# Raising the denominator to its floor on ScalarE, in two steps, in place of VectorE's maximum

## The chip, the cores and the metric

The kernel runs on one core of a Trainium2 chip. The metric is device time in microseconds (us), lower is better: the median of three runs of the kernel before is 617.07 us (617.06 to 617.1).

## The reference, cut to what matters

The reference applies two layers to `x` (4 batches, 512 positions, 512 channels, fp32). Each begins with the same kind of mixing over positions, which is the part that the change touches:

```
ek = exp(min(k, 30));  ekv = ek * v                       # k = v = the side input
nf, df = forward scans of ekv, ek with a decay;  nb, db = backward scans
euk = exp(min(u + k, 30))
num = nf + nb - ekv + euk * v
den = df + db - ek + euk
out = sigmoid(r) * (num / maximum(den, 1e-8)) * (0.8 + 0.2 * tf)
```

Layer 0 then runs a gated feed-forward network with FP4 weights (512 to 2 x 1408 to 512) and an RMS norm, layer 1 a layer norm with a routed spline lookup. Both add their result to `x`. What matters here is `maximum(den, 1e-8)`, once for each of 32 tiles.

## The kernel before, in words

**Work.** The mixing is cut into 32 steps (`steps`, lines 74 to 77): for each of the 4 batches, 4 channel blocks `m`, and the two layers `l`. A step `k` works on tiles of 128 channels x 512 positions in fp32. Four steps run ahead of the first batch (the prologue), then each of batches 0, 1 and 2 carries 8 steps and batch 3 the last 4.

**One step over the engines.** VectorE caps the side input (L1020); ScalarE takes its exponential (L582) and a scaled copy `vs` (L586); GpSimd multiplies them (L419). VectorE scans forward and backward (L1034, L1041). ScalarE writes exp(u + k) into one PSUM bank, `own_ps` (L595), and scales it there (L597). VectorE multiplies it with `vs` (L1050), adds the scans to it in place in the bank (`add_own`, L1058) and takes the maximum with the floor from the bank into `G` (`floor_under`, L1066). ScalarE makes a first guess of the reciprocal from the bits of `G` (`seed`, L602), GpSimd multiplies by it (L428, L430, after L426), ScalarE squares twice (L613), and VectorE multiplies the two factors in (L1074, L1086) and, in layer 0, the gate (L1095).

**Around it.** In each batch `b` an FFN loop runs over 11 pairs of tiles, `j` = 0 to 10. For each, TensorE makes gate and up products (L835 to L837), ScalarE takes tanh of the gate (`gate_tanh`, L770), VectorE makes silu (L1264) and the hidden tile (L1268), ScalarE rounds it to f16 (L788) and GpSimd keeps the rest (L532). Then come four row blocks `c` = 0 to 3 (`rows`) with the down projection, RMS norm, the mixing (ScalarE's tanh L706, VectorE L1188) and the layer norm.

**Order.** Each engine works through a queue written out by hand, in order. `SCAN_AT`, `WEIGH_AT` and `DIVIDE_AT` (lines 35 to 37) place the parts of a mixing step in the loop: in batches 0 to 2 VectorE's `add_own` and `floor_under` with ScalarE's `seed` lie at `j` = 0, 2, 4, 6, 8, 10 and in row blocks 0 and 1, and scans lie between them. In batch 3 they lie at `j` = 0, 3, 6, 9. Where a pair has both, ScalarE's order is L788, L582, L586, the seed L602, and then the tanh L770 of the next pair (`mix` and the loop, L751 to L797). In the row blocks the seed comes ahead of L582, L586 and the tanh L706 (L700 to L706). On GpSimd, `seeded` (L421 to L430) waits for the seed.

**Waits.** The next `own_exp` waits until the floor has been taken, since it overwrites the bank (L594). Each stage bumps a semaphore and the next waits for a constant.

Of the kernel before, what the change touches and what calls it, by code (L numbers as in the profile page):

```python
# [7 lines left out]
B, T, C = 4, 512, 512  # L8
P = 128
CT = C // P  # L10
# [47 lines left out]
def build_program(nc, xT, kT, x, cond, w0, w1, u0, u1, gu_pack, gu_scale, dn_pack, dn_scale,  # L58
                  gamma, beta, bases, slopes, oscale, out):
    f32, f16, bf16 = mybir.dt.float32, mybir.dt.float16, mybir.dt.bfloat16  # L60
    i32, u16 = mybir.dt.int32, mybir.dt.uint16
    ALU, ACT, AX = mybir.AluOpType, mybir.ActivationFunctionType, mybir.AxisListType.X
# [11 lines left out]
    steps = [(0, m, 0) for m in range(CT)]  # L74
# [13 lines left out]
    with ctx:  # L88
        def sb(name, shape, dt):
            return ctx.enter_context(nc.sbuf_tensor(name, shape, dt))  # L90

        def sem(name):
# [46 lines left out]
        cap = sb("cap", [P, 2, CT, B], f32)  # L139
        floor = sb("floor", [P, 2, CT, B], f32)  # L140
        wl = sb("wl", [P, 2, CT], f32)
        ul = sb("ul", [P, 2, CT], f32)
# [60 lines left out]
                 "own_exp_scaled edge_set forward_scanned backward_scanned own_value_ready "  # L203
                 "denominator_summed denominator_floored numerator_summed seed_ready denominator_seeded "
                 "numerator_seeded factor_squared first_factor_applied quotient_ready gate_tanh_ready "
# [353 lines left out]
        def _(a):  # L559
# [19 lines left out]
            def exponentials(n):  # L579
                b, m, _ = steps[first_of[n]]  # L580
                a.wait_ge(s["side_capped"], n + 1)
                a.activation(E[:, :], E[:, :], ACT.Exp).then_inc(s["exp_ready"], 1)  # L582
                if n >= 2:
                    a.wait_ge(s["own_value_ready"], last_of[n - 2] + 1)
                    a.wait_ge(s["exp_value_ready"], n - 1)
                a.activation(vs[:, n % 2, :], kbuf[:, n % 2, :], ACT.Copy, scale=sc[:, b:b + 1]).then_inc(s["value_scaled"], 1)  # L586

            def own_exp(k):

                b, m, l = steps[k]  # L590
                if not fresh[k]:
                    a.wait_ge(s["side_capped"], shares[k] + 1)
                if k >= 1:
                    a.wait_ge(s["denominator_floored"], k)  # L594
                a.activation(own_ps, kbuf[:, shares[k] % 2, :], ACT.Exp, bias=ul[:, l, m:m + 1]).then_inc(s["own_exp_ready"], 1)  # L595
                a.wait_ge(s["own_exp_ready"], k + 1)
                a.activation(own_ps, own_ps, ACT.Copy, scale=kappa[:, l, m, b:b + 1]).then_inc(s["own_exp_scaled"], 1)  # L597

            def seed(k):
                i = k % 2  # L600
                a.wait_ge(s["denominator_floored"], k + 1)
                a.activation(F[:, i, 0, :].bitcast(i32), G[:, i, 0, :].bitcast(i32), ACT.Copy, scale=-1.0, bias=SEED).then_inc(s["seed_ready"], 1)  # L602
# [23 lines left out]

            a.wait_ge(s["mixing_scales_ready"], 3)
            exponentials(0)
            own_exp(0)
            tanh_x(0, 0)  # L630
            scale_parts(0, gs_h, gu_a, 4096.0)
            exponentials(1)
            own_exp(1)
            seed(0)
            sign_carry(0)
            tanh_x(0, 1)
            squares(0)
            exponentials(2)
            own_exp(2)
            seed(1)  # L640
            sign_carry(1)
# [4 lines left out]
            squares(1)  # L646
            exponentials(3)
            own_exp(3)
            seed(2)
            sign_carry(2)  # L650
# [318 lines left out]
        def _(v):  # L969
# [90 lines left out]

            def floor_under(k):
                if k is not None:
                    b, m, l = steps[k]
                    i = k % 2
                    v.wait_ge(s["denominator_summed"], k + 1)
                    nc.vector.tensor_scalar(G[:, i, 0, :], own_ps, floor[:, l, m, b:b + 1], None, ALU.max).then_inc(s["denominator_floored"], 1)  # L1066

            def first_factor(k):
# [28 lines left out]
            def weigh_and_divide(w, r):  # L1097


                add_own(w)  # L1100
                first_factor(r)
                floor_under(w)
                second_factor(r)
                gate_input(r)
# [12 lines left out]
            v.wait_ge(s["decay_scale_ready"], 1)  # L1117
            flat = [t[:, :, :, :].rearrange("p l m b -> p (l m b)") for t in (decay, kappa, cap, floor)]
            link(nc.vector.tensor_tensor(decay[:, :, :, :].rearrange("p l m b -> p (l m) b"),
# [8 lines left out]
            nc.vector.tensor_scalar(flat[3], flat[1], 1e-8, None, ALU.mult).then_inc(s["mixing_scales_ready"], 1)  # L1128
            v.wait_ge(s["mixing_scales_ready"], 3)
            exponentials(0)  # L1130
# [4 lines left out]
            add_own(0)  # L1135
            floor_under(0)
            scans(1)
# [6 lines left out]
            add_own(1)  # L1144
            floor_under(1)
            products(0)
# [5 lines left out]
            add_own(2)  # L1152
            floor_under(2)
            products(1)
# [5 lines left out]
            add_own(3)  # L1160
            floor_under(3)
            for i in range(2, 5):
# [3 lines left out]
            def rows(t, first=True, second=True, third=True, mixes=(None, None, None, None), start=None):  # L1166
# [9 lines left out]
                add_own(w)  # L1176
                floor_under(w)
                if first:
# [244 lines left out]
```

## Time and profile before

| | us | share of span |
|---|---|---|
| median of the runs | 617.07 | |
| the profiled execution | 616.68 | |
| its span | 614.9 | |
| VectorE busy | 506.5 | 82% |
| TensorE matmul busy | 409.6 | 67% |
| GpSimd busy | 364.2 | 59% |
| ScalarE busy | 326.5 | 53% |

The profile is of one execution. Starts are counted from the start of the span. A share of busy time is an average over stages; which engine sets the pace of a stage is read from the waits in it.

### The profile page before, as it was taken

The page shows a single profiled execution, that of the slowest core. Times are in us where ns is not written, and L with a number is a line of the kernel's source. Part 1 is how long each engine was busy: PE and PEld are TensorE (multiplying, and loading weights), DVE is VectorE, ACT ScalarE, POOL GpSimd, SP SyncE. Part 2 cuts the span into 40 slices and gives each one's busy share as a digit, 9 for nine tenths or more (in the row PEclk, how much of TensorE's full clock was granted, in tenths as well). Part 3 has the DMA queues.
Part 4 walks back from the last instruction along what each step waited for, and adds up shares of the span by engine and source line. Part 5 has one row for each costly group of instructions (what it writes and reads, how often), then busy time and mean ns, then how long its engine had stood idle before and what let it go on. Part 6 is the DMA issues. An engine that isn't in the chain of part 4 may idle for free.

```text
span 614.9 us, 6121 instructions
## 1 busy us (share of the span) xinstructions
PE 409.6 (67%) x1866; PEld 183.8 (30%) x1878; DVE 506.5 (82%) x712; ACT 326.5 (53%) x628; POOL 364.2 (59%) x299
## 2 busy tenths in 40 slices
PE   0000156767779678879957896998678789997800
PEld 0000022323234234333423342434233334453500
DVE  3999858999998788999977889998867776676587
ACT  2654525455556667445477663646865433357505
POOL 2474777777775636847547377645664364435136
PEclk9999997898899789989998999899798889998555
DMA  7400020000051020000100200000000000040004
GB/s 256 182 18 17 1 86 2 16 18 17 18 202 56 1 86 17 19 17 19 34 17 1 85 19 17 28 24 19 19 0 18 18 0 1 3 174 0 1 1 104
DMA packets 14513, 25.06 MB, mean 41 GB/s; under 512 B 3152, under 2 KB 3344, under 8 KB 14480
## 3 DMA queue, kind: packets, MB, share of 16 engines
q1 hardware_dynamic: 13040, 24.62, 11.4%
q0 software_dynamic: 1440, 0.04, 0.7%
q8 instruction: 15, 0.25, 0.2%
q14 instruction: 18, 0.15, 0.1%
HBM read 20.42 MB, written 4.24 MB: 40 GB/s over the span
## 4 chain that ended last, share of the span: by engine, by line
DVE 43%; issue 21%; POOL 12%; ACT 10%; PE 8%; POOLq 0%; DVEq 0%; ACTq 0%
DVE F L1034 10%; DVE G L1041 6%; DVE F L1050 3%; DVE ps L1058 3%; DVE G L1066 3%; DVE Tg L1268 2%; DVE Tg L1264 2%; POOL EU L428 2%; POOL G L430 2%; POOL G L426 2%; PE ps L885 2%; DVE ps L1086 1%; DVE wg_lo L1010 1%; ACT Tg L770 1%; PE ps L940 1%
## 5 line engine op out<-in xcount | busy, mean ns | idle before, releaser
L835 PE MATMUL ps<-base_hi,wg_hi 128*128 128x512 f16 x352 | 142.8, 406 | 87.9 <-DVE Tg L1264 50.2
L836 PE MATMUL ps<-base_lo,wg_hi 128*128 128x512 f16 x352 | 142.7, 406 | 0.0
L837 PE MATMUL ps<-base_hi,wg_lo 128*128 128x512 f16 x352 | 142.1, 404 | 0.0
L532 POOL TENSOR_TENSOR h_lo<-Tg,h_hi 128x512 f16<-128x512 f32 x44 | 52.0, 1182 | 112.2 <-ACT h_hi L788 112.0
L788 ACT ACTIVATE h_hi<-Tg 128x512 f16<-128x512 f32 x44 | 27.6, 628 | 117.8 <-DVE Tg L1268 117.8
L938 PE MATMUL ps<-wd_hi,h_hi 128*128 128x512 f16 x176 | 69.4, 394 | 26.3 <-DVE xf L1188 21.2
L1041 DVE TENSOR_TENSOR_SCAN G<-ps,F 128x512 f32<-128x512 f32 x64 | 78.9, 1275 | 1.1
L835 PEld LDWEIGHTS ps<-base_hi,wg_hi 128*128 128x128 f16 x352 | 36.2, 103 | 144.8 <-DVE Tg L1264 61.5
L419 POOL TENSOR_TENSOR ekv<-E,vs 128x512 f32<-128x512 f32 x32 | 40.7, 1270 | 52.8 <-ACT E L582 34.3
L940 PE MATMUL ps<-wd_hi,h_lo 128*128 128x512 f16 x176 | 69.0, 392 | 0.6
L939 PE MATMUL ps<-wd_lo,h_hi 128*128 128x512 bf16 x164 | 64.5, 393 | 0.0
L837 PEld LDWEIGHTS ps<-base_hi,wg_lo 128*128 128x128 bf16 x352 | 36.4, 103 | 47.3 <-issue 10.4
L836 PEld LDWEIGHTS ps<-base_lo,wg_hi 128*128 128x128 f16 x352 | 36.2, 103 | 41.4 <-issue 8.7
L428 POOL TENSOR_TENSOR EU<-G,F 128x512 f32<-128x512 f32 x32 | 43.3, 1354 | 7.1 <-ACT F L602 7.1
L426 POOL TENSOR_TENSOR G<-G,F 128x512 f32<-128x512 f32 x32 | 42.2, 1319 | 4.7 <-DVE F L1050 4.7
L1034 DVE TENSOR_TENSOR_SCAN F<-ps,ekv 128x512 f32<-128x512 f32 x32 | 38.3, 1197 | 7.4 <-POOL ekv L419 7.4
L430 POOL TENSOR_TENSOR G<-G,F 128x512 f32<-128x512 f32 x32 | 44.2, 1382 | 0.0
L1264 DVE SCALAR_TENSOR_TENSOR Tg<-Tg,ps 128x512 f32<-128x512 f32 x44 | 29.6, 673 | 14.2 <-ACT Tg L770 14.1
L602 ACT ACTIVATE F<-G 128x512 int32<-128x512 int32 x32 | 20.1, 627 | 39.1 <-DVE G L1066 39.1
L1034 DVE TENSOR_TENSOR_SCAN F<-ps,E 128x512 f32<-128x512 f32 x32 | 38.9, 1215 | 1.5 <-ACT E L582 1.5
L1074 DVE SCALAR_TENSOR_TENSOR ps<-ps,G 128x512 f32<-128x512 f32 x32 | 22.2, 692 | 17.2 <-ACT ps L613 17.2
L613 ACT ACTIVATE ps<-EU 128x512 f32<-128x512 f32 x32 | 19.0, 595 | 30.4 <-POOL G L430 30.4
(169 smaller groups left out, 887.9 us busy)
## 6 DMA issues: line engine op xcount, KB each, us to landing
kbuf<-in_kT SPq DMA_DIRECT2D x32, 256.0 KB, 3.1
xTb<-in_xT SPq DMA_DIRECT2D x4, 1024.0 KB, 5.1
z<-in_x SPq DMA_DIRECT2D x4, 1024.0 KB, 9.4
out<-z SPq DMA_DIRECT2D x16, 256.0 KB, 2.6
h_lo<-in_gu_pack SPq DMA_DIRECT2D x1, 704.0 KB, 6.6
xf<-in_gu_scale SPq DMA_DIRECT2D x1, 704.0 KB, 7.8
z<-in_dn_pack SPq DMA_DIRECT2D x1, 640.0 KB, 11.4
h_hi<-in_dn_scale SPq DMA_DIRECT2D x1, 640.0 KB, 11.9
```

Source lines behind the costliest of these rows:

```text
L426: g.tensor_tensor(G[:, i, 1, :], G[:, i, 1, :], F[:, i, 1, :], ALU.add).then_inc(s["numerator_summed"], 1)
L428: g.tensor_tensor(EU[:, i, :], G[:, i, 0, :], F[:, i, 0, :], ALU.mult).then_inc(s["denominator_seeded"], 1)
L430: g.tensor_tensor(G[:, i, 1, :], G[:, i, 1, :], F[:, i, 0, :], ALU.mult).then_inc(s["numerator_seeded"], 1)
L532: g.tensor_tensor(h_lo[:, j, :], Tg[:, j % 2, :], h_hi[:, j, :], ALU.subtract).then_inc(s["hidden_low"], 1)
L835: nc.tensor.matmul(dst, wg_hi[:, m, cols], base_hi[:, m, :], start=(m == 0), stop=False)
L836: nc.tensor.matmul(dst, wg_hi[:, m, cols], base_lo[:, m, :], start=False, stop=False)
L837: return nc.tensor.matmul(dst, wg_lo[:, m, cols], base_hi[:, m, :], start=False, stop=(m == CT - 1))
L938: nc.tensor.matmul(dst, h_hi[:, j, rows], wd_hi[:, j, :], start=(j == 0), stop=False)
L939: nc.tensor.matmul(dst, h_hi[:, j, rows], wd_lo[:, j, :], start=False, stop=False)
L940: last = nc.tensor.matmul(dst, h_lo[:, j, rows], wd_hi[:, j, :], start=False, stop=(j == PAIRS - 1))
L1034: nc.vector.tensor_tensor_scan(F[:, i, dst, :], d.broadcast_to([P, T]), src[:, :], 0.0, ALU.mult, ALU.add).then_inc(s["forward_scanned"], 1)
L1041: nc.vector.tensor_tensor_scan(rev(G[:, i, dst, :]), d.broadcast_to([P, T]), rev(F[:, i, dst, :]), edge_ps[:, dst:dst + 1], ALU.mult, ALU. ...
```

## The change

ScalarE takes the floor now. From the bank it writes Relu(den - floor) into `G`, with a new per-channel table `under` (minus the floor) as bias, and then adds the floor back in place with Identity and the floor as bias. Both stand in `seed`, ahead of the guess. The next `own_exp` waits for the first of the two only. VectorE's maximum is gone from all 32 steps. VectorE makes `under` with one more small instruction at the start. In the prologue, `seed(k)` moves ahead of `own_exp(k + 1)` on ScalarE.

```diff
+        under = sb("under", [P, 2, CT, B], f32)
...
                 if k >= 1:
-                    a.wait_ge(s["denominator_floored"], k)
+                    a.wait_ge(s["denominator_lowered"], k)
...
             def seed(k):
+                b, m, l = steps[k]
                 i = k % 2
+                a.wait_ge(s["denominator_summed"], k + 1)
+                a.activation(G[:, i, 0, :], own_ps, ACT.Relu, bias=under[:, l, m, b:b + 1]).then_inc(s["denominator_lowered"], 1)
+                a.wait_ge(s["denominator_lowered"], k + 1)
+                a.activation(G[:, i, 0, :], G[:, i, 0, :], ACT.Identity, bias=floor[:, l, m, b:b + 1]).then_inc(s["denominator_floored"], 1)
                 a.wait_ge(s["denominator_floored"], k + 1)
                 a.activation(F[:, i, 0, :].bitcast(i32), G[:, i, 0, :].bitcast(i32), ACT.Copy, scale=-1.0, bias=SEED).then_inc(s["seed_ready"], 1)
...
             exponentials(1)
+            seed(0)
             own_exp(1)
-            seed(0)
...
-            def floor_under(k):
-                if k is not None:
-                    b, m, l = steps[k]
-                    i = k % 2
-                    v.wait_ge(s["denominator_summed"], k + 1)
-                    nc.vector.tensor_scalar(G[:, i, 0, :], own_ps, floor[:, l, m, b:b + 1], None, ALU.max).then_inc(s["denominator_floored"], 1)
...
                 add_own(w)
                 first_factor(r)
-                floor_under(w)
                 second_factor(r)
                 gate_input(r)
...
+            nc.vector.tensor_scalar(flat[4], flat[1], -1e-8, None, ALU.mult).then_inc(s["mixing_scales_ready"], 1)
```

## Rows read from the trace of the kernel before

**Rows 1.** The page, part 1: busy us, share of span, instructions.

```profile
PE 409.6 (67%) x1866; PEld 183.8 (30%) x1878; DVE 506.5 (82%) x712; ACT 326.5 (53%) x628; POOL 364.2 (59%) x299
```

**Rows 2.** The page, part 4: the chain that ended last, by engine.

```profile
DVE 43%; issue 21%; POOL 12%; ACT 10%; PE 8%; POOLq 0%; DVEq 0%; ACTq 0%
```

**Rows 3.** Groups by line: busy us, mean ns of one | idle before, releaser.

```profile
L1066 DVE TENSOR_SCALAR G<-ps,floor 128x512 f32<-128x512 f32 x32 | 23.9, 746 | 0.6
L586 ACT ACTIVATE vs<-kbuf,sc 128x512 f32<-128x512 f32 x32 | 22.6, 706 | 0.0
L595 ACT ACTIVATE ps<-kbuf,ul 128x512 f32<-128x512 f32 x32 | 21.7, 677 | 12.2 <-DVE G L1066 12.2
L613 ACT ACTIVATE ps<-EU 128x512 f32<-128x512 f32 x32 | 19.0, 595 | 30.4 <-POOL G L430 30.4
L698 ACT ACTIVATE xf<-xf,stat 128x512 f32<-128x512 f32 x15 | 12.2, 813 | 0.5
L562 ACT ACT_TABLE_LOAD x1 | 1.3, 1283 | 0.8 <-PEq L1413 0.8
```

**Rows 4.** Instructions in order, ScalarE and VectorE, batch 1, pair 2: start us, us.

```profile
245.91 0.71 ACT L586 ACTIVATE vs<-kbuf,sc 128x512 f32<-128x512 f32 x1
246.78 0.63 ACT L602 ACTIVATE F<-G 128x512 int32<-128x512 int32 x1 [0.15 <-DVE G L1066]
247.31 0.58 ACT L770 ACTIVATE Tg<-ps 128x512 f32<-128x512 f32 x1
...
244.74 0.75 DVE L1058 SCALAR_TENSOR_TENSOR ps<-ps,cap,G 128x512 f32<-128x512 f32 x1
...
247.92 0.69 DVE L1264 SCALAR_TENSOR_TENSOR Tg<-Tg,ps 128x512 f32<-128x512 f32 x1 [0.59 <-ACT Tg L770]
```

**Rows 5.** The same view, ScalarE, batch 0, pair 2.

```profile
119.15 0.63 ACT L602 ACTIVATE F<-G 128x512 int32<-128x512 int32 x1 [0.27 <-DVE G L1066]
```

**Rows 6.** The same view, VectorE and ScalarE, batch 1, row block 0.

```profile
306.53 0.75 DVE L1058 SCALAR_TENSOR_TENSOR ps<-ps,cap,G 128x512 f32<-128x512 f32 x1
...
308.10 0.63 ACT L602 ACTIVATE F<-G 128x512 int32<-128x512 int32 x1 [4.51 <-DVE G L1066]
```

**Rows 7.** The same view, VectorE and ScalarE, batch 1, pair 4.

```profile
261.73 0.74 DVE L1058 SCALAR_TENSOR_TENSOR ps<-ps,cap,G 128x512 f32<-128x512 f32 x1
...
263.75 0.63 ACT L602 ACTIVATE F<-G 128x512 int32<-128x512 int32 x1 [3.96 <-DVE G L1066]
```

**Rows 8.** The same view, VectorE, batch 1, pair 10.

```profile
297.96 0.69 DVE L1074 SCALAR_TENSOR_TENSOR ps<-ps,G 128x512 f32<-128x512 f32 x1
...
299.22 0.68 DVE L1086 SCALAR_TENSOR_TENSOR ps<-F,ps 128x512 f32<-128x512 f32 x1
```

**Rows 9.** The same view, VectorE and GpSimd, batch 1, pairs 2 to 4.

```profile
243.15 0.42 DVE L1020 TENSOR_SCALAR E<-kbuf 128x512 f32<-128x512 f32 x1
...
255.75 0.99 DVE L1020 TENSOR_SCALAR E<-kbuf 128x512 f32<-128x512 f32 x1
...
255.31 1.15 POOL L532 TENSOR_TENSOR h_lo<-Tg,h_hi 128x512 f16<-128x512 f32 x1
```

**Rows 10.** The same view, VectorE and GpSimd, the prologue.

```profile
10.88 0.17 DVE L1128 TENSOR_SCALAR floor<-kappa 128x32 f32<-128x32 f32 x1
...
88.34 1.22 DVE L1034 TENSOR_TENSOR_SCAN F<-ps,ekv 128x512 f32<-128x512 f32 x1 [6.57 <-POOL ekv L419]
...
69.41 1.44 POOL L428 TENSOR_TENSOR EU<-G,F 128x512 f32<-128x512 f32 x1 [0.85 <-ACT F L602]
```

**Rows 11.** The same view, ScalarE and GpSimd, batch 3, pair 9.

```profile
529.93 0.63 ACT L602 ACTIVATE F<-G 128x512 int32<-128x512 int32 x1 [0.83 <-DVE G L1066]
...
531.52 1.27 POOL L428 TENSOR_TENSOR EU<-G,F 128x512 f32<-128x512 f32 x1
```

**Rows 12.** The same view, VectorE, batch 0, pairs 2 and 3.

```profile
116.06 0.42 DVE L1010 TENSOR_SCALAR wg_lo<-wg_lo 128x1024 uint16<-128x1024 uint16 x1
...
121.63 1.43 DVE L1010 TENSOR_SCALAR wg_lo<-wg_lo 128x1024 uint16<-128x1024 uint16 x1
```

More of the change, by code:

```diff
@@ L203, in build_program @@
                  "own_exp_scaled edge_set forward_scanned backward_scanned own_value_ready "
-                 "denominator_summed denominator_floored numerator_summed seed_ready denominator_seeded "
+                 "denominator_summed denominator_lowered denominator_floored numerator_summed seed_ready denominator_seeded "
                  "numerator_seeded factor_squared first_factor_applied quotient_ready gate_tanh_ready "
@@ L625, in split_base @@
                     a.activation(base_hi[:, m, :], xTb[:, m, :], ACT.Copy).then_inc(s["input_high"], 1)
-            a.wait_ge(s["mixing_scales_ready"], 3)
+            a.wait_ge(s["mixing_scales_ready"], 4)
             exponentials(0)
@@ L638, in _ @@
             exponentials(2)
+            seed(1)
             own_exp(2)
-            seed(1)
             sign_carry(1)
@@ L647, in _ @@
             exponentials(3)
+            seed(2)
             own_exp(3)
-            seed(2)
             sign_carry(2)
@@ L1117, in _ @@
             v.wait_ge(s["decay_scale_ready"], 1)
-            flat = [t[:, :, :, :].rearrange("p l m b -> p (l m b)") for t in (decay, kappa, cap, floor)]
+            flat = [t[:, :, :, :].rearrange("p l m b -> p (l m b)") for t in (decay, kappa, cap, floor, under)]
             link(nc.vector.tensor_tensor(decay[:, :, :, :].rearrange("p l m b -> p (l m) b"),
@@ L1128, in _ @@
             nc.vector.tensor_scalar(flat[3], flat[1], 1e-8, None, ALU.mult).then_inc(s["mixing_scales_ready"], 1)
-            v.wait_ge(s["mixing_scales_ready"], 3)
+            nc.vector.tensor_scalar(flat[4], flat[1], -1e-8, None, ALU.mult).then_inc(s["mixing_scales_ready"], 1)
+            v.wait_ge(s["mixing_scales_ready"], 4)
             exponentials(0)
@@ L1135, in _ @@
             add_own(0)
-            floor_under(0)
             scans(1)
@@ L1144, in _ @@
             add_own(1)
-            floor_under(1)
             products(0)
@@ L1152, in _ @@
             add_own(2)
-            floor_under(2)
             products(1)
@@ L1160, in _ @@
             add_own(3)
-            floor_under(3)
             for i in range(2, 5):
@@ L1176, in rows @@
                 add_own(w)
-                floor_under(w)
                 if first:
```

## The prediction, made before the changed kernel was run

> **What bounds the kernel now.** I read the page first, then the chain of waits in order of time, then the instructions of each engine in order, stretch by stretch, and last the groups by line for the durations. The page says that VectorE is the fullest engine (82%) and that ScalarE has room (53%) [rows 1], and the chain that ended last runs through VectorE for 43% of the span and through ScalarE for 10% [rows 2]. From that alone the change looks like a gift: 32 instructions of 746 ns leave the full engine [rows 3]. The reader should then ask of each of the 32 places what is late just behind it. Batch 1, pair 2 is the pattern [rows 4]: ScalarE finishes `vs`, stands idle 0.15 us for VectorE's maximum, makes the seed, and only then takes the tanh of the next gate, because its queue has that order. VectorE is out of work and idle for 0.59 us, and what releases its L1264 is that tanh. So behind the maximum it is not VectorE's own work that is late but the row seed, tanh, L1264. VectorE is the bound in the scans between these places, and the maximum does not lie there.
>
> **The price of the pair.** Added are 32 Relu and 32 Identity activations of 128x512 fp32 with a per-channel bias. No row shows the Relu. L595, an activation with a per-channel bias, takes 677 ns, and L613, the same shapes of operand with constants only, 595 [rows 3], so a bias table costs 82 ns. I take 0.67 us for the Relu (L595's row is the nearest: it too has the bank on one side). Identity from SBUF to SBUF is nearest to L586, 706 ns, with one table. Each is followed by an instruction that waits for it; a seed follows its releaser by 0.04 us at most (L1058 ends at 307.28 in [rows 6] and I let the Relu start at 307.32), and I take 0.03 behind an instruction of the same engine. From the start of the Relu to the start of the seed: 0.67 + 0.03 + 0.706 + 0.03 = 1.435 us. Bounds: without any cost of the tables, 0.595 + 0.595 = 1.19; with L698's 813 ns (two tables) for Identity and 0.75 for the Relu, 1.62.
>
> The Trainium skill ("ScalarE: Activation LUTs", What ACT_TABLE_LOAD costs) gives an activation with one pointer operand 280 ns + 0.833 ns per element, 706 ns at 512. L586's row agrees to the nanosecond; by it the pair with its waits would cost 1.47 us and not 1.435, 0.7 us more over the 20 places counted below. The same page's rules for kernel authors say to use VectorE, not ScalarE, for relu, max and add. Its reason (16-bit modes) does not hold for this fp32 tile, but its direction is what the rows say: 746 ns there against 1.37 us of two instructions here.
>
> **Where the pair lies on the path, place by place.** At each the new seed starts at (start of the Relu) + 1.435. Start of the Relu is the later of two: the bank is ready (end of L1058 + 0.04), or ScalarE is free. Back-to-back activations start 0.10 us before the end of the one before (tanh at 247.31, seed ends 247.41 in [rows 4]).
>
> (a) Pairs 2, 6, 8 of batches 1 and 2, six places. ScalarE is free at 245.91 + 0.71 - 0.10 = 246.52, the bank since 245.49; the seed started at 246.78, so the old gap is 0.26. Each place costs 1.435 - 0.26 = 1.175 [rows 4]: 7.05.
> (b) Pairs 2, 4, 6 of batch 0, three places. The idle 0.27 before the seed puts the free moment at 119.15 - 0.27 - 0.10 = 118.78, an old gap of 0.37 [rows 5]: 3 x 1.065 = 3.20.
> (c) Row blocks 0 and 1 of batches 0 to 2, six places, pair 0 of batch 0 and the last step of the prologue: ScalarE has been idle, the Relu starts behind L1058 where the maximum did. Old gap 308.10 - 307.32 = 0.78 [rows 6]; each costs 0.655. In the row blocks L582, L586 and the tanh L706 stand behind the seed, and VectorE (block 0) or GpSimd's product (block 1) waits for them. In the prologue GpSimd waits 0.85 us for the seed at 69.41, then works without a pause until the product for which VectorE stands idle 6.57 us [rows 10]. 8 x 0.655 = 5.24. Pair 8 of batch 0 is as these within 0.02: 0.64.
> (d) Pair 4 of batches 1 and 2: here L1074 stood between L1058 and the maximum, the old gap is 263.75 - 262.51 = 1.24 [rows 7]: 2 x 0.2 = 0.40.
> (e) Pair 10 of batches 0 to 2: no tanh follows, VectorE goes on to scans by itself. L1086 starts at 299.22; without the maximum it starts behind L1074 at 297.96 + 0.69 + 0.03 = 298.68 [rows 8]: 3 x -0.54 = -1.62. These are the only places where the removed work was on the path of its own engine.
> (f) Pair 4 of batches 1 and 2: VectorE's cap L1020 takes 0.99 us at 255.75 while GpSimd subtracts until 256.46, and 0.42 where GpSimd is idle [rows 9]. VectorE arrives 1.2 us later, GpSimd does not (its long selection ends when it did), so the stretch goes: 2 x -0.57 = -1.14.
> (g) One more 32-element instruction at the start, 0.17 us long and overlapping [rows 10]: +0.1.
>
> **At nothing.** Pair 0 of batches 1 and 2: the tanh of the next pair comes ahead of it, VectorE waits for a product of GpSimd, and the pair fills idle ScalarE time. In batch 3, GpSimd's chain carries the time and comes to its seeded product later than the seed: at pair 9 the new seed starts at 529.93 + 0.655 = 530.59 and ends at 531.22, the product starts at 531.52 [rows 11]. That cover of 0.3 us is the thinnest of the three; where it is gone, the place costs what it is short by. The other three steps of the prologue: the seed stands ahead of the next `own_exp` now, so it comes earlier than it did or as early, and `own_exp`, 1.2 us later at most, has slack. The semaphore of the bank costs nothing: its setter is ahead in the same queue.
>
> **Sum.** 7.05 + 3.20 + 5.24 + 0.64 + 0.40 - 1.62 - 1.14 + 0.1 = 13.87 us over 20 places that cost. The profiled execution has 616.68 us (span 614.9 and 1.78 around it), 0.39 below the median; the sum is added to either, 630.5 and, for the median, 617.07 + 13.9 = 631.0 us. The bounds of the pair move it by 20 x (1.19 - 1.435) = -4.9 and 20 x (1.62 - 1.435) = +3.7: 626.1 to 634.7.
>
> **Rivals.**
> 1. VectorE's relief decides (faster). Place: the idle of L1264. If ScalarE could take the pair in idle time at the 20 places, each would give back the maximum's 0.66 us of VectorE's queue: 617.07 - 13.2 = 604. VectorE's 82% speaks for it [rows 1]. It needs at least 1.4 us of slack between the bank and the tanh; the idle with the tanh as releaser [rows 4] says there is none. 4%.
> 2. Delayed VectorE work escapes GpSimd and runs faster, as in (f), more widely. In batch 0 the unpacking L1010 takes 1.43 us beside GpSimd and 0.42 apart from it [rows 12]. If it and its product escaped in half of four odd pairs, some 4 us come back: 627. Against it, GpSimd's own work there is long, and most of a shift by 1.07 us still falls beside it. 12%, of which 3 points lie so low that no change can be told.
> 3. The thin covers of batch 3 and of pair 0 fail, because the pair is dearer than I think or the seed arrives behind the product: 6 places by up to 0.6 us, with the high end of the pair: 636. 11%.
> 4. Relu is not in the function set that is loaded. The trace has one load of 1283 ns for Exp, Tanh, Square, Copy, Identity and Sign [rows 3]; two loads at 20 places would be 51 us: 682. 2%. The Trainium skill (same page, Table sets) has relu in every set; by that rule nothing is loaded.
>
> My forecast has 71%. A measurement of this kernel tells 0.2% (1.2 us) from no change. Faster 4%, same 3%, slower 93%. The range is the bounds of the pair and the middle of rivals 2 and 3: 625.5 to 635.5 us.
>
> **What would show it.** L1066 gone; Relu 0.67 and Identity 0.71 us each; from the bank to the seed 1.44 us; VectorE's idle before L1264 in batch 1, pair 2, up from 0.59 us by the place's 1.175 and the maximum's share of the queue, to about 2.3; batch 1 longer by about 4 us and batch 3 by none; VectorE's busy time down by 23.9, ScalarE's up by 44. Wrong would be: a time under 625, batch 3 longer by over 1 us, a second table load, or a GpSimd product L428 that waits for the seed in batches 1 to 3 at places where it did not.

## The result, and the profile after

The changed kernel takes 633.64 us (median of 4 runs, 633.49 to 633.83), the kernel before 617.09 beside it (617.06 to 617.27): a ratio of 1.0271, 95% interval 1.0259 to 1.0283. It is 16.6 us slower, where 13.9 was forecast; the time lies in the range and under the rival with the thin covers (636). The profiled execution has 633.83 us, its span is 632.1 (before 616.68 and 614.9), so the two traces are 17.2 us apart and the medians 16.6. What follows reads the traces, and "late" is always against the trace of the kernel before.

Busy time and the chain that ended last, of the kernel after (answers [rows 1] and [rows 2]):

```profile
PE 418.5 (66%) x1866; PEld 184.8 (29%) x1878; DVE 486.1 (77%) x681; ACT 368.9 (58%) x692; POOL 363.4 (57%) x299
DVE 37%; issue 19%; ACT 17%; POOL 13%; PE 7%; POOLq 0%; DVEq 0%; ACTq 0%
```

VectorE has 20.4 us less to do and ScalarE 42.4 more, where 23.9 and 44 were forecast: those were sums of single durations, and neighbours on one engine overlap (the maximum takes 0.75 us at 23.18, and the next instruction starts at 23.85). VectorE's share of the chain fell by 6 points and ScalarE's rose by 7, while the whole became longer. The groups by line (columns as in [rows 3]):

```profile
L604 ACT ACTIVATE G<-ps,under 128x512 f32<-128x512 f32 x32 | 21.6, 676 | 30.6 <-DVE ps L1064 30.5
L606 ACT ACTIVATE G<-G,floor 128x512 f32<-128x512 f32 x32 | 23.1, 722 | 1.0
L608 ACT ACTIVATE F<-G 128x512 int32<-128x512 int32 x32 | 20.2, 630 | 1.0
L563 ACT ACT_TABLE_LOAD x1 | 1.3, 1283 | 0.8 <-PEq L1407 0.8
```

Relu is L604, Identity L606, the seed L608. There is still one table load, so Relu costs no reloading.

Batch 1, pair 2, ScalarE and then VectorE, answers [rows 4] (start us, us, engine, line):

```profile
255.20 0.71 ACT L587 ACTIVATE vs<-kbuf,sc 128x512 f32<-128x512 f32 x1
255.81 0.67 ACT L604 ACTIVATE G<-ps,under 128x512 f32<-128x512 f32 x1
256.51 0.72 ACT L606 ACTIVATE G<-G,floor 128x512 f32<-128x512 f32 x1
257.26 0.63 ACT L608 ACTIVATE F<-G 128x512 int32<-128x512 int32 x1
257.80 0.58 ACT L776 ACTIVATE Tg<-ps 128x512 f32<-128x512 f32 x1
...
255.41 0.69 DVE L1085 SCALAR_TENSOR_TENSOR q<-F,ps 128x512 f32<-128x512 f32 x1
258.41 0.69 DVE L1258 SCALAR_TENSOR_TENSOR Tg<-Tg,ps 128x512 f32<-128x512 f32 x1 [2.31 <-ACT Tg L776]
```

ScalarE has no pause at all between `vs` and the tanh, and VectorE, done with L1085 at 256.10, stands idle 2.31 us for that tanh (0.59 before). The gap between VectorE's L1085 and its silu product grew by what the maximum left and by what the pair added. Summed over the kernel, in the table of waits (us in all, times, longest), this wait of VectorE reads, in the kernel before and in the one after:

```profile
DVE Tg L1264 <- ACT Tg L770: 14.1, 17, 1.4
```

```profile
DVE Tg L1258 <- ACT Tg L776: 38.7, 17, 3.6
```

17 times in both, 24.6 us more: VectorE lost 20.4 us of work and got more than that back in this one wait.

**Where the 17.2 us lie.** For each place, how much later VectorE's silu product (L1264 before, L1258 after) starts in the trace of after, less what it was late at the place before:

| place | predicted | measured |
|---|---|---|
| start (an input's transfer, 8.11 and 8.53) | 0 | +0.42 |
| `under` and the prologue | +0.76 | +1.05 |
| batch 0, pair 0 | +0.66 | +0.69 |
| batch 0, pair 1 | 0 | +1.40 |
| batch 0, pairs 2, 4, 6 | 3 x 1.07 | +1.09, +1.08, +1.09 |
| batch 0, pairs 3, 5, 7 | 0 | +0.13, +0.14, +0.15 |
| batch 0, pairs 8 and 9 | +0.64, 0 | +0.66, +0.56 |
| batch 0, pair 10 and row blocks | +0.77 | +0.84 |
| batches 1 and 2 each, pair 0 | 0 | 0 |
| batches 1 and 2 each, pairs 2, 6, 8 | 3 x 1.175 | 3 x 1.20 |
| batches 1 and 2 each, pair 4 | -0.37 | -0.35 and -0.32 |
| batches 1 and 2 each, pair 10 and row blocks | +0.77 | +0.85 |
| batch 3 | 0 | 0 |
| sum | 13.9 | 17.5 |

Behind batch 3's loop 0.5 us of these 17.5 is regained, in the wait for TensorE's last products. TensorE's granted clock was 0.89 of 2.4 GHz in the 8 us ahead of them, against 0.84 before, and stood at 0.50 (1.2 GHz) behind in both; whether that is the reason is not shown. The spans end 17.2 us apart.

### The profile page after: what moved, and what is told of

It is laid out like the page before. It is cut to its first block, busy times and chain, and to the rows that moved or that the text cites. A ratio compares the mean times of both kernels' runs of the same rounds, so it can differ in the third digit from the quotient of the medians.

```text
span 632.1 us, 6154 instructions
## 1 busy us (share of the span) xinstructions
PE 418.5 (66%) x1866; PEld 184.8 (29%) x1878; DVE 486.1 (77%) x681; ACT 368.9 (58%) x692; POOL 363.4 (57%) x299
## 4 chain that ended last, share of the span: by engine, by line
DVE 37%; issue 19%; ACT 17%; POOL 13%; PE 7%; POOLq 0%; DVEq 0%; ACTq 0%
DVE F L1040 9%; DVE G L1047 6%; DVE F L1056 3%; ACT G L606 2%; DVE Tg L1262 2%; ACT G L604 2%; ACT E L583 2%; POOL EU L429 2%; POOL G L431 2%; ACT vs L587 2%; DVE Tg L1258 2%; PE ps L891 2%; POOL G L427 2%; DVE ps L1064 2%; DVE ps L1085 1%
## 5 line engine op out<-in xcount | busy, mean ns | idle before, releaser
L841 PE MATMUL ps<-base_hi,wg_hi 128*128 128x512 f16 x352 | 144.9, 412 | 96.6 <-DVE Tg L1258 57.5
L842 PE MATMUL ps<-base_lo,wg_hi 128*128 128x512 f16 x352 | 144.5, 411 | 0.0
L843 PE MATMUL ps<-base_hi,wg_lo 128*128 128x512 f16 x352 | 143.7, 408 | 0.0
L533 POOL TENSOR_TENSOR h_lo<-Tg,h_hi 128x512 f16<-128x512 f32 x44 | 53.8, 1223 | 124.9 <-ACT h_hi L794 124.6
L944 PE MATMUL ps<-wd_hi,h_hi 128*128 128x512 f16 x176 | 70.9, 403 | 24.1 <-DVE xf L1182 19.5
L946 PE MATMUL ps<-wd_hi,h_lo 128*128 128x512 f16 x176 | 70.8, 402 | 0.6
L945 PE MATMUL ps<-wd_lo,h_hi 128*128 128x512 bf16 x164 | 66.1, 403 | 0.0
L1258 DVE SCALAR_TENSOR_TENSOR Tg<-Tg,ps 128x512 f32<-128x512 f32 x44 | 29.6, 673 | 38.8 <-ACT Tg L776 38.7
L427 POOL TENSOR_TENSOR G<-G,F 128x512 f32<-128x512 f32 x32 | 42.2, 1318 | 4.7 <-DVE F L1056 4.7
L431 POOL TENSOR_TENSOR G<-G,F 128x512 f32<-128x512 f32 x32 | 43.1, 1346 | 0.0
L604 ACT ACTIVATE G<-ps,under 128x512 f32<-128x512 f32 x32 | 21.6, 676 | 30.6 <-DVE ps L1064 30.5
L944 PEld LDWEIGHTS ps<-wd_hi,h_hi 128*128 128x128 f16 x176 | 18.0, 102 | 50.1 <-DVE xf L1182 21.6
```

What stands on the lines that cost most here:

```text
L427: g.tensor_tensor(G[:, i, 1, :], G[:, i, 1, :], F[:, i, 1, :], ALU.add).then_inc(s["numerator_summed"], 1)
L431: g.tensor_tensor(G[:, i, 1, :], G[:, i, 1, :], F[:, i, 0, :], ALU.mult).then_inc(s["numerator_seeded"], 1)
L533: g.tensor_tensor(h_lo[:, j, :], Tg[:, j % 2, :], h_hi[:, j, :], ALU.subtract).then_inc(s["hidden_low"], 1)
L841: nc.tensor.matmul(dst, wg_hi[:, m, cols], base_hi[:, m, :], start=(m == 0), stop=False)
L842: nc.tensor.matmul(dst, wg_hi[:, m, cols], base_lo[:, m, :], start=False, stop=False)
L843: return nc.tensor.matmul(dst, wg_lo[:, m, cols], base_hi[:, m, :], start=False, stop=(m == CT - 1))
```

## The experiments

All are ratios to the kernel before, timed beside it on the same chip, with 95% intervals.

### The pair in one stage at a time

Four kernels have the pair (Relu and Identity) in some steps only and keep the maximum on VectorE in the others; they differ in one list (steps 0 to 3 are the prologue, 4 to 11 batch 0, 12 to 27 batches 1 and 2, 28 to 31 batch 3). Only the first of them keeps the prologue's new order; all four keep the instruction that makes `under`.

```diff
+    ON = [0, 1, 2, 3]
...
-                a.wait_ge(s["denominator_summed"], k + 1)
-                a.activation(G[:, i, 0, :], own_ps, ACT.Relu, bias=under[:, l, m, b:b + 1]).then_inc(s["denominator_lowered"], 1)
+                if k in ON:
+                    a.wait_ge(s["denominator_summed"], k + 1)
+                    a.activation(G[:, i, 0, :], own_ps, ACT.Relu, bias=under[:, l, m, b:b + 1]).then_inc(s["denominator_lowered"], 1)
...
+                else:
+                    a.wait_ge(s["denominator_kept"], kept_to[k])
...
+                if k is not None and k not in ON:
+                    v.wait_ge(s["denominator_summed"], k + 1)
+                    nc.vector.tensor_scalar(G[:, i, 0, :], own_ps, floor[:, l, m, b:b + 1], None, ALU.max).then_inc(s["denominator_kept"], 1)
```

> The pair on ScalarE in the four prologue steps only, VectorE's maximum in the other 28. Path theory (the cost is at single places, read from where L1264 shifts): two places of 0.69 us, less 0.4 that GpSimd gains, so +1.0 us, 618.1. Load theory (each of 32 steps costs its share of the 16.55): +2.1, 619.2.

> The pair in the eight steps of batch 0 only. Path theory with contention: seven places where the seed is late (0.69, three of 1.09, 0.66, two of 0.69), 0.54 back at pair 10, and 2.3 us by which VectorE's 16-bit unpacking is stretched beside GpSimd: +7.8, 624.9. Path theory without the stretch as a true cost: +5.4, 622.5. Load theory: +4.1, 621.2.

> The pair in the sixteen steps of batches 1 and 2 only. Path theory: 4.1 us a batch, +8.2, 625.3. Load theory: +8.3, the same, so this run tests only that the parts add up.

> The pair in the last four steps only. Path theory: GpSimd's chain covers the seed, +0.1 at most, 617.2. Load theory: +2.1, 619.2. If GpSimd's seeded product (L428) waits for the seed, the thin-cover rival holds after all.

Measured:

| pair in | us | ratio | less before |
|---|---|---|---|
| prologue | 618.19 | 1.0017 (1.0007 to 1.0026) | +1.1 |
| batch 0 | 625.03 | 1.0128 (1.0111 to 1.0145) | +7.9 |
| batches 1 and 2 | 625.41 | 1.0137 (1.0120 to 1.0154) | +8.3 |
| batch 3 | 617.67 | 1.0008 (0.9998 to 1.0018) | +0.6 |

A cost that went with the number of instructions added would be about 2, 4, 8 and 2 us. Batch 0 pays twice its share, with the same increments in its trace as in the table above (0.68, 1.39, 1.08, 0.14, 1.08, 0.13, 1.09, 0.14, 0.66, 0.56, 0.85). Batch 3's interval includes no change, and its trace shows none that lasts within the batch: it is 0.29 us late from its start on, and 0.2 later still in TensorE's last products behind the loop. The four sum to 17.9 us, in which `under` (0.1 us) is counted four times, and the whole change costs 16.6; with intervals of about 0.6 us on each of the first and last and 1 on each of the two large ones, I can't say that these differ. What the parts do show is which places pay.

### Does VectorE's relief buy anything: the Relu alone

This kernel leaves out adding the floor back.

```diff
                 a.wait_ge(s["denominator_lowered"], k + 1)
-                a.activation(G[:, i, 0, :], G[:, i, 0, :], ACT.Identity, bias=floor[:, l, m, b:b + 1]).then_inc(s["denominator_floored"], 1)
-                a.wait_ge(s["denominator_floored"], k + 1)
```

> The changed kernel without the Identity: the floor is not added back, the guess reads max(den - floor, 0). The seed then starts 0.72 us behind the start of the Relu in place of 1.47. Path theory: the 20 places and the prologue's extra one give back 0.75 us each, about 15.8, and some of the stretch: 617 to 618.5, about as before, though VectorE has lost 24 us of work. If VectorE's relief were worth anything on the path, it would lie well under 617, at 605 or less.

Measured: 615.94 us, ratio 0.9981 (0.9971 to 0.9991), just below the range expected. The busy times of its page, and its ScalarE in batch 1, pair 2:

```profile
PE 413.2 (67%) x1866; PEld 184.2 (30%) x1878; DVE 486.3 (79%) x681; ACT 346.6 (56%) x660; POOL 364.1 (59%) x299
```

```profile
246.22 0.67 ACT L604 ACTIVATE G<-ps,under 128x512 f32<-128x512 f32 x1
246.91 0.63 ACT L606 ACTIVATE F<-G 128x512 int32<-128x512 int32 x1
```

VectorE is relieved of as much as in the kernel after (486.3 us busy), ScalarE needs only 0.69 us from the start of the Relu to the seed, and the kernel gains 1.2 us. At pairs 2, 6 and 8 of batches 1 and 2 even this one instruction costs 0.45 us a place (0.69 less the old gap of 0.26), and at pairs 2, 4 and 6 of batch 0 0.33; pair 4 and the row blocks give it back. So the 1.2 us is a net figure. With the 3.7 us that the Relu costs at these nine places put back, everything that got faster is worth 4.9 us, a part of it VectorE's unpacking in batch 0 and not relief. That is far from the 13 us of the first rival and from the 20 us of work that VectorE lost: the relief is worth little in this order of work, and what makes the change slow is ScalarE's length between bank and seed.

### One more instruction at each place

Here the floor is added back twice.

```diff
-                a.wait_ge(s["denominator_floored"], k + 1)
+                a.wait_ge(s["denominator_floored"], 2 * k + 1)
+                a.activation(G[:, i, 0, :], G[:, i, 0, :], ACT.Identity, bias=floor[:, l, m, b:b + 1]).then_inc(s["denominator_floored"], 1)
+                a.wait_ge(s["denominator_floored"], 2 * k + 2)
```

> The changed kernel with the Identity done twice (the floor is added back twice), so a third activation of 0.72 us with its wait 0.75. Path theory: 21 places x 0.75 = +15.8 over 633.6, and the covers that were thin give way (pair 0 of batches 1 and 2, pair 9 of batch 3, pair 10): up to 5 more. 649 to 654. Load theory (24 us of ScalarE work, half of it felt as before): 633.6 + 0.5 x 24 = 645.

Measured: 646.96 us, ratio 1.0484 (1.0466 to 1.0501), 13.3 us over the kernel after, less than the 649 to 654 expected, and by the number alone nearer to the 645 of the load theory. The places decide between the two. At a place on the path the third instruction costs what the model says (1.95 us at pair 2 of batch 1 against 1.20, 1.83 to 1.85 against 1.09 in batch 0), and at pair 0 of batches 1 and 2 it still costs nothing. Batch 3's cover gives way, as I had expected: GpSimd's seeded product now waits 0.19 and 0.52 us for the seed, and the batch costs 0.8 us. What I had not expected are the odd pairs of batch 0. Each of the five gives back, against the kernel after, the 0.75 us that the third instruction costs at the even pair ahead of it, 3.8 us together, and that is what the sum lacks. Pairs 3, 5 and 7 cost 0.13 to 0.15 us each in the kernel after and give back 0.61 here. At pair 3 the unpacking of weights, L1010 of the kernel before, takes 0.80 us here and 1.43 there [rows 12]. This is the escape that my second rival described, and it came with 1.84 us more lateness a place, not with 1.09.

### What the unpacking of batch 0 costs: GpSimd made light

Pair 1 of batch 0 costs 1.40 us although the change does nothing there. VectorE and then GpSimd before:

```profile
103.35 0.97 DVE L1010 TENSOR_SCALAR wg_lo<-wg_lo 128x1024 uint16<-128x1024 uint16 x1
...
105.92 1.48 DVE L1010 TENSOR_SCALAR wg_lo<-wg_lo 128x1024 uint16<-128x1024 uint16 x1
107.44 1.53 DVE L1013 TENSOR_TENSOR wg_hi<-wg_lo,h_hi 128x1024 f16<-128x1024 f16 x1
...
107.08 1.33 POOL L532 TENSOR_TENSOR h_lo<-Tg,h_hi 128x512 f16<-128x512 f32 x1
```

VectorE and then GpSimd after:

```profile
105.51 1.50 DVE L1016 TENSOR_SCALAR wg_lo<-wg_lo 128x1024 uint16<-128x1024 uint16 x1
107.05 1.65 DVE L1019 TENSOR_TENSOR wg_hi<-wg_lo,h_hi 128x1024 f16<-128x1024 f16 x1
108.61 1.37 DVE L1016 TENSOR_SCALAR wg_lo<-wg_lo 128x1024 uint16<-128x1024 uint16 x1
110.02 2.50 DVE L1019 TENSOR_TENSOR wg_hi<-wg_lo,h_hi 128x1024 f16<-128x1024 f16 x1
...
109.67 2.30 POOL L465 TENSOR_TENSOR wg_lo<-wg_lo,xf 128x1024 bf16<-128x1024 f16 x1
```

The same two shapes take 0.97 or 1.50 and 1.53 or 2.50 us, and the four instructions 5.62 us before and 7.02 after: the whole 1.40. The last product starts 0.35 us behind a GpSimd product of the same size and is done 0.55 us behind its end (112.52 and 111.97). Before, it started during a shorter GpSimd instruction, L532, and was done 0.56 us behind the end of that one (108.97 and 108.41). The other three stand the same way to GpSimd, in both kernels: each is done 0.28 or 0.56 us behind the end of the GpSimd instruction during which it started. So the time of such a VectorE instruction is set by which GpSimd instruction it meets, and how early. To test that GpSimd's product of 128x1024 counts here, it is cut down to 128x32 in the kernel before and in the one with the pair in batch 0. These two kernels leave out most low parts of batch 0's unpacked weights:

```diff
                         for i in unpack_with(j):
-                            low_product(i)
+                            low_product(i, 8)
```

> The kernel before, but GpSimd's share of the unpacking in batch 0 (L464, 12 of the 17 tiles) works on 8 of up to 512 or 256 columns, so that most low parts of those weights stay codes. Only the reference point for the next run. GpSimd is off the path there, but VectorE's 16-bit instructions stop stretching where they stood beside L464: 2 to 6 us under the kernel before.

> The same lightening with the pair in the eight steps of batch 0 (as in p_batch0, which was 7.9 us over the kernel before). Contention theory: of those 7.9, 2.3 to 2.4 are unpacking instructions of VectorE that were stretched beside GpSimd; with L464 gone the pair should cost 5.5 to 6.3 over light_max. Rival: the 2.4 come with the pair itself (a slower write of ScalarE, a wait that I misread), then 7.9 again.

Measured: 613.64 us with the maximum (0.9946, 0.9928 to 0.9963) and 619.10 with the pair in batch 0 (1.0030, 1.0018 to 1.0042). The pair costs 5.5 us between them and 7.9 in p_batch0. VectorE and GpSimd in pair 1, the second of its two tiles, with the pair and light work:

```profile
105.16 0.41 DVE L1026 TENSOR_SCALAR wg_lo<-wg_lo 128x1024 uint16<-128x1024 uint16 x1
105.61 0.69 DVE L1029 TENSOR_TENSOR wg_hi<-wg_lo,h_hi 128x1024 f16<-128x1024 f16 x1
...
105.31 0.36 POOL L469 TENSOR_TENSOR wg_lo<-wg_lo,xf 128x32 bf16<-128x32 f16 x1 [0.63 <-DVE wg_hi L1029]
```

and with the pair in batch 0 and the full work:

```profile
107.30 1.38 DVE L1025 TENSOR_SCALAR wg_lo<-wg_lo 128x1024 uint16<-128x1024 uint16 x1
108.71 2.49 DVE L1028 TENSOR_TENSOR wg_hi<-wg_lo,h_hi 128x1024 f16<-128x1024 f16 x1
```

0.41 and 0.69 us against 1.38 and 2.49. With light work pair 1 gives back 0.53 us where it cost 1.39 with the full work, pairs 3, 5 and 7 cost 0.02 each and not 0.14, and the even ones 1.09 as before. These two differences, 1.9 and 0.4, are 2.3 of the 2.5 us that the pair costs less, so that much hangs on this product of GpSimd, by its own length and by the time at which it lets GpSimd come to the instructions behind it; the couple doesn't part the two. Pair 9 doesn't hang on it: it costs 0.53 with light work too. Its L1016 runs beside GpSimd's reciprocal products (L427 to L431), which the light kernels keep, and takes 1.32 us in the kernel after, 0.77 before, 0.89 and 0.33 in the light couple.

### The order changed: the tanh ahead of the pair

My reading says that the tanh's place behind the seed makes the pair dear. In the FFN loop the tanh of the next gate is put ahead of it, once in the kernel after and once in the kernel before:

```diff
+                if weigh is not None and between is not None:
+                    between()
                 if weigh is not None and i < PAIRS:
                     seed(weigh)
...
-                    mix(b, j)
-                    if not early and j + 1 < PAIRS:
+                    mix(b, j, (lambda: gate_tanh(b, j + 1)) if ahead else None)
+                    if rest and not ahead:
                         gate_tanh(b, j + 1)
```

> The changed kernel with ScalarE's tanh of the next gate ahead of the pair and the seed in the FFN pairs; nothing else is changed. Path theory: the places in pairs 0 to 8 cost nothing any more (7.2 + 4.6 + 0.4), the idle that VectorE had there before goes too (about 9), and so does the maximum's 0.66 at 13 places, which is on VectorE's path only now: about 606, under both kernels. If it is ScalarE's load or the pair's own cost, no more than a few us come back: 630.

> The same order in the kernel before, with VectorE's maximum. Path theory: the idle of 0.6 to 1.1 us before L1264 goes at 13 places, about 10 us: 607 to 609. It stays above the pair's kernel with this order by what the maximum costs VectorE at 13 places (8 us), less what the pair still costs in the row blocks and the prologue (about 5).

Measured: 605.70 us with the pair (ratio 0.9816, 0.9800 to 0.9833), 603.93 with the maximum (0.9787, 0.9770 to 0.9803). The same edit is worth 27.9 us to the kernel after and 13.2 to the kernel before. I expected 607 to 609 of the maximum, above the kernel with the pair, and missed twice. I held that with the tanh out of the way VectorE's queue, and so the maximum in it, would set the pace. And I counted only the idle time at 13 places, about 10 us; batch 0's pairs 3, 5 and 7 give back 0.55 to 0.57 us each besides (the unpacking takes 0.87 us at pair 3, not 1.43), and pair 4 of batches 1 and 2 1.1 us each where the idle was 0.59. VectorE and then ScalarE in batch 1, pair 2, with the maximum:

```profile
240.15 0.74 DVE L1070 TENSOR_SCALAR G<-ps,floor 128x512 f32<-128x512 f32 x1
...
241.41 0.68 DVE L1268 SCALAR_TENSOR_TENSOR Tg<-Tg,ps 128x512 f32<-128x512 f32 x1
...
240.68 0.57 ACT L772 ACTIVATE Tg<-ps 128x512 f32<-128x512 f32 x1
241.16 0.62 ACT L602 ACTIVATE F<-G 128x512 int32<-128x512 int32 x1
```

and VectorE with the pair:

```profile
240.96 0.69 DVE L1077 SCALAR_TENSOR_TENSOR ps<-ps,G 128x512 f32<-128x512 f32 x1
241.69 0.69 DVE L1089 SCALAR_TENSOR_TENSOR q<-F,ps 128x512 f32<-128x512 f32 x1
242.70 0.69 DVE L1262 SCALAR_TENSOR_TENSOR Tg<-Tg,ps 128x512 f32<-128x512 f32 x1 [0.32 <-ACT Tg L778]
```

With the maximum VectorE has no idle time ahead of L1268, and the tanh ended at 241.25, 0.16 us before it starts: the two chains, VectorE's with the maximum and ScalarE's row L790, L582, L586, L772, end almost together. Without the maximum VectorE is done earlier and waits for the tanh (0.32 us; 6.0 us in 13 places, against 1.4 us in 2). The 0.66 us that leave VectorE's queue bring 0.12 us at pairs 2, 6 and 8, because ScalarE's row is next. From pair 10 over the row blocks, where the order is still the old one, the pair costs 0.85 to 0.87 us a batch, and that keeps it behind.

### The same in the row blocks

```diff
-                if first and mixes[1] is not None:
-                    seed(mixes[1])
                 if first and mixes[3] is not None:
                     exponentials(shares[mixes[3]])
                 if first:
                     a.wait_ge(s["x1_ready"], t + 1)
                     a.activation(y_bank(c), z[:, t, :], ACT.Tanh, scale=0.5).then_inc(s["x1_tanh_ready"], 1)
+                    if mixes[1] is not None:
+                        seed(mixes[1])
```

> The kernel before with both orders: the gate tanh ahead of the seed in the pairs, and in the row blocks the exponential, the copy and the tanh L706 ahead of the seed. Path theory: over tanh_first_max (603.9), row block 0 gains 1.0 us and row block 1 up to 2.7 (GpSimd's product starts when ScalarE's copy ends, which now is made in its idle time): 3 to 3.7 us a batch, 593 to 596.

> The same with the pair on ScalarE. In the row blocks the pair is then behind the tanh and off the path, and the maximum's 0.66 us leaves VectorE ahead of its L1181, so the pair gains in the row blocks what it lost: 591 to 595, level with or a little under both_first_max. If it stays 1.8 us or more over it, as with the first order alone, the pair costs time that does not come from the row blocks: 595 to 598.

Measured: 594.36 us with the maximum (0.9632, 0.9615 to 0.9650), 594.17 with the pair (0.9630, 0.9613 to 0.9647), both within the times expected. Row block 0 of batch 1 with the pair, ScalarE and VectorE:

```profile
294.71 0.60 ACT L710 ACTIVATE ps<-z 128x512 f32<-128x512 f32 x1 [0.74 <-DVE z L1179]
295.24 0.67 ACT L604 ACTIVATE G<-ps,under 128x512 f32<-128x512 f32 x1
...
295.34 0.69 DVE L1186 SCALAR_TENSOR_TENSOR xf<-ps,xf 128x512 f32<-128x512 f32 x1 [0.67 <-ACT ps L710]
```

The mixing's tanh starts as soon as VectorE's `z` is there, and the Relu stands behind it. In that order the pair is no worse than the maximum. Against what I had expected, it gains nothing in the row blocks: from pair 10 over the blocks it still costs 0.15 to 0.18 us a batch, where it cost 0.85. The 0.99 us that it is late when batch 0 begins comes back in the pairs (0.12 to 0.14 at pairs 2, 6 and 8, 0.41 to 0.42 at pair 4 of batches 1 and 2). Either kernel is 22.8 to 23.0 us faster than the kernel before, so the best version found owes its time to the order, and the engine that takes the floor no longer matters to it.

## Why the prediction was right or wrong

**The main reading was right.** Behind the maximum the row seed, tanh, L1264 was late, not VectorE's own work. The forecast of 1.175 us for pairs 2, 6, 8 measured 1.20, 1.065 for pairs 2, 4, 6 of batch 0 measured 1.08 to 1.09, pair 4 of batches 1 and 2 gave back 0.35 (0.37 forecast), the idle before the silu product came to 2.31 us, and pair 0 and batch 3 added nothing. The first rival (VectorE's relief, 604 us) fell in two ways: by 16.6 us of loss, and by the kernel with the Relu alone, which has all of the relief and gained 1.2 us. The third (thin covers, 636) came near in its time and not in its mechanism: no GpSimd product waits for its seed in batch 3. The fourth (table loads) fell with the one load in the trace. Batch 3's product, the thinnest cover, still starts behind its seed:

```profile
548.18 0.63 ACT L608 ACTIVATE F<-G 128x512 int32<-128x512 int32 x1
...
549.09 1.27 POOL L429 TENSOR_TENSOR EU<-G,F 128x512 f32<-128x512 f32 x1
```

0.28 us of cover are left (seed's end at 548.81), where 0.30 was forecast [rows 11]. It took a third instruction to use it up.

**The size of the pair was short by 0.035 us.** From Relu to seed the trace has 1.45 us in batch 1, pair 2 and 1.47 in the mean of the places on the path: Relu 676 ns and Identity 722, not 670 and 706. Over 20 places that is 0.7 us. The price by the Trainium skill ("ScalarE: Activation LUTs", What ACT_TABLE_LOAD costs), 1.47 us with its waits, was the nearer of the two in its sum; the Relu came out under its 706 ns and Identity over it.

**The term for the unpacking of batch 0 was missing, and rival 2 had its sign wrong.** The sum held nothing for the odd pairs; the rival said that VectorE, 1.07 us later, would escape GpSimd and give back 4 us. Measured: 1.40 us lost at pair 1, 0.56 at pair 9, 0.42 at pairs 3, 5 and 7 together, 2.4 in all; with GpSimd's unpacking product light the places but pair 9 cost 2.3 us less, and pair 9's part is the same kind of stretch beside other GpSimd products. I had written that "most of a shift by 1.07 us still falls beside it", which was true, and taken the result for nothing, which was not: what counts is how much is left of the GpSimd instruction that VectorE meets, and 0.69 us more at pair 0 made it meet a longer one at pair 1. The escape does come in the kernel with one more instruction. For the cap in (f), where I had looked at the two ends in the trace, it came out as forecast:

```profile
264.58 1.17 POOL L533 TENSOR_TENSOR h_lo<-Tg,h_hi 128x512 f16<-128x512 f32 x1
...
266.24 0.42 DVE L1026 TENSOR_SCALAR E<-kbuf 128x512 f32<-128x512 f32 x1
```

0.42 us instead of 0.99 [rows 9]; GpSimd was done at 265.75.

**"The other three steps of the prologue" at nothing was wrong.** I followed the seeds, which do come earlier, and gave `own_exp` slack, but not what stands behind both in ScalarE's queue. The third step, ScalarE and VectorE, before:

```profile
55.30 0.69 ACT L595 ACTIVATE ps<-kbuf,ul 128x512 f32<-128x512 f32 x1 [8.58 <-DVE G L1066]
57.12 1.04 ACT L577 ACTIVATE wg_lo<-wg_lo 128x1024 uint16<-128x1024 uint16 x1
...
64.40 0.70 DVE L1074 SCALAR_TENSOR_TENSOR ps<-ps,G 128x512 f32<-128x512 f32 x1 [2.75 <-ACT ps L613]
```

and after:

```profile
55.01 0.69 ACT L604 ACTIVATE G<-ps,under 128x512 f32<-128x512 f32 x1 [7.79 <-DVE ps L1064]
58.32 1.05 ACT L578 ACTIVATE wg_lo<-wg_lo 128x1024 uint16<-128x1024 uint16 x1
...
65.59 0.70 DVE L1073 SCALAR_TENSOR_TENSOR ps<-ps,G 128x512 f32<-128x512 f32 x1 [3.60 <-ACT ps L619]
```

From L577 on ScalarE works without a pause to the squares (L613) for which VectorE waits, so its 1.20 us of lateness arrive whole: 0.50 from the start and `under`, and 0.69 of the pair, the price of the places in (c). VectorE's own queue in the prologue runs beside GpSimd, too, before:

```profile
35.83 2.12 DVE L1010 TENSOR_SCALAR wg_lo<-wg_lo 128x1024 uint16<-128x1024 uint16 x1
...
34.57 3.09 POOL L458 TENSOR_TENSOR xf<-xf,h_hi 128x1536 bf16<-128x1536 f16 x1
```

and after:

```profile
35.53 2.91 DVE L1016 TENSOR_SCALAR wg_lo<-wg_lo 128x1024 uint16<-128x1024 uint16 x1
...
35.06 3.09 POOL L459 TENSOR_TENSOR xf<-xf,h_hi 128x1536 bf16<-128x1536 f16 x1
```

VectorE comes 0.30 us earlier and needs 0.79 us longer: it is done 0.29 us behind GpSimd's subtraction in both (37.95 and 37.66; 38.44 and 38.15). That takes back what the missing maximum gave and costs nothing more. The kernels with the Relu alone and with one more instruction have the same 2.91 us there, and yet VectorE reaches the instruction after the squares 0.02, 0.77 and 1.53 us late with one, two and three activations, the start taken off: it goes with ScalarE's row. Behind the last seed GpSimd's chain regains 0.43 us, and VectorE waits for that chain in [rows 10] and here:

```profile
89.81 1.22 DVE L1040 TENSOR_TENSOR_SCAN F<-ps,ekv 128x512 f32<-128x512 f32 x1 [9.62 <-POOL ekv L420]
```

88.34 before, 1.47 us later now: 0.42 of the start, 0.1 for `under`, 0.69 of the third step, 0.69 of the last, less 0.43. By the kernel with the pair in the prologue alone it costs 1.1 us (0.75 forecast).

**The start** is no part of the change: VectorE's first reduction waits for an input's transfer, to 8.11 us before and to 8.53 after (8.31 in the trace with the pair in batch 3 alone). Without this 0.42 the traces are 16.8 us apart.

```profile
8.53 0.69 DVE L1110 TENSOR_REDUCE tf<-Tg 128x4 f32<-128x512 f32 x1 [8.53 <-DMA Tg<-in_cond]
```

The misses, then, in us, by the table: 0.4 start, 0.3 prologue, 2.4 stretch in batch 0, and 0.5 in the other rows of batches 0 to 2, which is the pair's size; together the 3.6 by which the table's sums differ. The stated range was made from the pair's price and from rivals 2 and 3, while what moved the time from 631.0 to 633.6 was mostly a term that the sum lacked. That the time lies inside the range is in part luck.

**Open**: whether the four parts' sum and the whole's 16.6 differ at all; and what shifts TensorE's last products by 0.2 to 0.5 us.

## What to carry to other kernels

Before work is moved off the fullest engine, look at the wait just behind each place where it stands: here the 82% engine was waiting there for the engine that was to take the work, and 20 us of relief bought a loss of 16.6. The queue's order was worth more than the engine: moving one tanh ahead of work for which nobody nearby waits gained 13 us in the kernel before and 28 in the one after. And a sum over places has a second term wherever the shifted engine runs beside GpSimd: list its 16-bit SBUF instructions there and ask which GpSimd instruction each will now meet, and how much of it will be left.

## What the runs showed of the hardware

VectorE's 16-bit instructions between SBUF tiles take 0.41 to 0.42 us (`uint16` 128x1024, one input) and 0.69 us (product of two f16 inputs) where they meet no large GpSimd instruction, and up to 2.92 and 2.50 us where they start during one. Their time is then set by that instruction's end. In the traces of all fourteen kernels, wherever both show singly, the first kind is done 0.27 to 0.30 us behind it (124 times) and the second 0.54 to 0.57 us (118 times), whatever their start: what they need alone, less 0.13 or 0.14. The fp32 cap of [rows 9] fits too, done 0.28 us behind GpSimd's end at 256.46 and 0.42 us long alone.

It holds the other way round. A GpSimd product of 128x512 fp32, 1.26 to 1.27 us alone, takes 1.44 to 1.47 where such a VectorE instruction has 0.31 to 0.34 us left at its start, and 1.71 to 1.72 where it has 0.58 to 0.60. That is why GpSimd's instructions in batch 0 change by 0.2 to 0.5 us with VectorE's arrival.

The Trainium skill ("SBUF — State Buffer", SBUF: two separate sides) says that the port pair of these two engines is locked, for its whole instruction, by whichever starts first, a GpSimd instruction or one of VectorE in a 2-port mode or with two SBUF inputs, and that the other waits. These traces agree: whichever starts second does its work behind the other's end, and the profile shows its wait as busy time.

The cost to VectorE is thus what is left of GpSimd's instruction when it arrives, and a shift alone does not give even its sign: in batch 0, where the even pairs add 1.09 us of lateness each the odd ones cost 0.13 to 0.15 us, and where they add 1.84 the odd ones give back 0.61.
